# A four-layer chain of FFNs and mixers: the shared chunks of block 3 run behind their tile runs, and the next routing comes one pair nearer

**Profile.** The page is one execution under the profiler, slowest core; times in us unless marked ns, Lnnn a source line. Parts: engine busy times, 40 slices in busy tenths (PEclk is TensorE's granted clock), DMA queues, the critical chain, the costliest instruction groups (busy, mean ns, idle before and its releaser), DMA issues.

```text
span 1337.3 us, 20230 instructions
## 1 busy us (share of the span) xinstructions
PE 1125.8 (84%) x6055; PEld 923.5 (69%) x6055; DVE 737.8 (55%) x2323; ACT 531.4 (40%) x1010; POOL 593.8 (44%) x575
## 2 busy tenths in 40 slices
PE   4999997588888998998355499999999767799994
PEld 3786774366677886776343389999756455799994
DVE  4763365545635564347534265667877565455554
ACT  3422343365534432344231144444424225466663
POOL 3580243231213222134777601676714777007775
PEclk9799998899988999999577799999999868899997
DMA  9622434930000044762422376888601222569997
GB/s 319 268 84 71 141 116 138 330 111 1 0 1 32 33 179 164 272 221 95 142 99 101 105 240 201 275 274 263 185 1 56 103 105 103 158 201 286 290 292 230
DMA packets 125158, 210.08 MB, mean 157 GB/s; under 512 B 15280, under 2 KB 104752, under 8 KB 123184
## 3 DMA queue, kind: packets, MB, share of 16 engines
q1 hardware_dynamic: 100480, 141.64, 31.7%
q0 software_dynamic: 24576, 67.14, 16.2%
HBM read 129.56 MB, written 101.19 MB: 173 GB/s over the span
## 4 chain that ended last, share of the span: by engine, by line
PE 54%; POOL 16%; issue 11%; DVE 9%; DMA 5%; ACT 4%; SPq 0%; POOLq 0%; ACTq 0%; DVEq 0%
PE ps L885 16%; POOL xd L622 13%; PE ps L907 7%; PE ps L792 5%; PE ps L852 5%; PE ps L804 4%; PE ps L864 3%; PE ps L1040 3%; POOL G L637 2%; PE ps L1174 2%; PE ps L1047 2%; DMA xd_in<-xd 1%; DMA G<-yd,slot_of 1%; DMA xd<-xnt,slot_of 1%; PE ps L901 1%
## 5 line engine op out<-in xcount | busy, mean ns | idle before, releaser
L637 POOL DMA_INDIRECT G<-yd,slot_of x256 | 251.2, 981 | 324.8 <-DMA yd<-yo 253.2
L622 POOL DMA_INDIRECT xd<-xnt,slot_of x256 | 254.0, 992 | 158.5 <-issue 76.6
L885 PE MATMUL ps<-WE,xT 128*128 x1016 | 189.8, 330 | 0.6 <-issue 0.2
L2008 DVE TENSOR_TENSOR hid<-hid,ps 128x192 f32<-128x192 f32 (+2 forms) x168 | 65.4, 390 | 188.1 <-ACT hid L1471 187.8
L885 PEld LDWEIGHTS ps<-WE,xT 128*128 128x128 f32 x1016 | 164.4, 192 | 2.2 <-issue 1.9
L1442 ACT ACTIVATE xT<-ps 128x512 f32<-128x512 f32 (+1 forms) x168 | 99.0, 590 | 142.3 <-PE ps L852 141.9
L1987 DVE SCALAR_TENSOR_TENSOR XT<-G,wt,XT 128x256 f32<-128x256 f32 x256 | 123.7, 488 | 54.8 <-DMA G<-yd,slot_of 45.6
L852 PE MATMUL ps<-ident,xd_in 128*128 128x128 f32 x664 | 102.5, 277 | 31.0 <-DMA xd_in<-xd 26.5
L1311 ACT ACTIVATE S<-ps 128x512 f32<-128x512 f32 (+1 forms) x72 | 42.7, 594 | 208.9 <-PE ps L792 204.3
L1471 ACT ACTIVATE hid<-ps 128x192 f32<-128x192 f32 (+2 forms) x168 | 60.5, 360 | 163.1 <-PE ps L885 163.0
L852 PEld LDWEIGHTS ps<-ident,xd_in 128*128 128x128 f32 x664 | 81.6, 143 | 43.7 <-issue 27.1
(11 more groups left out here) (243 smaller groups left out, 2191.0 us busy)
## 6 DMA issues: line engine op xcount, KB each, us to landing
xd_in<-xd SPq DMA_DIRECT2D x164, 256.0 KB, 4.2
yd<-yo SPq DMA_DIRECT2D x164, 256.0 KB, 3.3
WE<-w SPq DMA_DIRECT2D x8, 1280.0 KB, 7.2
W0E<-w0e SPq DMA_DIRECT2D x2, 4864.0 KB, 23.7
xd<-xnt,slot_of POOLq DMA_INDIRECT x256, 2.4
G<-yd,slot_of POOLq DMA_INDIRECT x256, 4.1
XT<-x_in SPq DMA_DIRECT2D x4, 512.0 KB, 5.8
out<-XT SPq DMA_DIRECT2D x16, 128.0 KB, 3.5
```

Source lines behind the costliest of these rows:

```text
L622: nc.gpsimd.indirect_dma_start(xd[f // 2][:, :], bass.IndirectOffsetOnAxis(ap=slot_of[:, t, k:k + 1], axis=0), xnt[:, t, :], None).then_in ...
L637: nc.gpsimd.indirect_dma_start(G[:, n % G_RING, :], None, yd[f // 2][0:min(ly.early[t][k] * 2, ly.TILES) * P, :], bass.IndirectOffsetOnAxi ...
L885: last = mm(dst, xT[:, q % 2, a, k, :], flat[:, bass.ds(expert[2 * q + a] + k * 2 * ly.H, 2 * ly.H)], start=(k == 0), stop=(k == KD - 1))
L2008: tt(hid[:, q % 2, 0:m, 0:ly.H], hid[:, q % 2, 0:m, 0:ly.H], src, ALU.mult).then_inc(TL.hid, 1)
```

**Starting point.**

- median of 3 runs: 1339.93 us
- the profiled execution, its own time: 1339.11 us
- its span in the trace: 1337.3 us
- TensorE matmuls, busy: 1125.8 us (84%)
- VectorE, busy: 737.8 us (55%)
- GpSimd, busy: 593.8 us (44%)
- ScalarE, busy: 531.4 us (40%)
- chain that ended last, by engine: TensorE 54%, GpSimd 16%, issue 11%, VectorE 9%, DMA 5%, ScalarE 4%

**Computes.**

```python
x = x + 0.5 * ffn0(layernorm(x))     # 8 experts, top 2, width 176; shared width 352
x = x + mix0(layernorm(x))           # RWKV-like time and channel mixing
x = x + 0.5 * ffn0(layernorm(x))     # the same weights again
x = x + 0.5 * ffn1(layernorm(x))     # 32 experts, top 6, width 96; shared width 192
x = x + attn1(layernorm(x))          # linear attention with rotary embedding
x = x + 0.5 * ffn1(layernorm(x))

def ffn(x):                          # layernorm before each step in the kernel
    w, chosen = top_k(scores(x @ gate_w), K)
    routed = sum over chosen e of w[e] * (silu(x @ wg[e]) * (x @ wu[e])) @ wd[e]
    return routed + (silu(x @ sg) * (x @ su)) @ sd
```

**Modification.** LATE is 3: the three shared chunks of block 3 of FFN 0 leave the preparation and run in the first step of the mixing; those of FFN 1 ("d0") leave DRAIN and run first in prepare2, among the routing of FFN 2. Their x operand is made from a turn of its own, or lies in memory that stays free. W0E is reloaded in two parts, the first (3 of 8 experts) as soon as the mixing is done with that memory. FFN 1 ranks its block 3 two chunks sooner. FFN 2's first two blocks are routed one pair sooner, GpSimd's order of gathers and scatters is changed, GpSimd also splits WS1 ahead of the first gather, and VectorE adds gathered rows one pair nearer. Of the eight loads of WE five go out at pairs 4 to 8 and three behind the tile run. FFN 2's chunks alternate between two sets of PSUM banks.

```diff
+LATE = 3
+X2_RING = 3
...
-            add(("s", f, b), ("s1", "s3")[f - 2], f, b, SH1, (2,) if f == 2 else (2, 6))
+            add(("s", f, b), ("s1", "s3")[f - 2], f, b, SH1, (2, 6))
...
-DRAIN = [ch for b in range(NB) for ch in RUN["s", 1, b][0]]
+DRAIN = [ch for b in range(LATE) for ch in RUN["s", 1, b][0]]
...
+        XH[0, LATE] = XH[1, 1]
...
             sp.wait_ge(CK.gu, RUN["c", 3][0][-1].i + 1)
+            sp.wait_ge(A0.crm, NB)
+            sp.dma_start(W0E[:, 0:3, :], w0e[:, 0:3, :]).then_inc(w0e_in, 16)
             sp.wait_ge(CK.gu, RUN["s", 1, 1][0][-1].i + 1)
             sp.wait_ge(F_NORM[1].lo, 2)
             sp.wait_ge(RT.logits, 4 + 2)
-            sp.wait_ge(A0.crm, NB)
-            sp.dma_start(W0E[:], w0e).then_inc(w0e_in, 16)
+            sp.dma_start(W0E[:, 3:, :], w0e[:, 3:, :]).then_inc(w0e_in, 16)
             sp.wait_ge(CK.sum, GROUP["c", 3] + 1)
             def next_weights(i):
-                if i == 1:
-                    sp.wait_ge(CK.sum, GROUP["s", 1, 3] + 1)
+                if i == 4:
+                    sp.wait_ge(CK.sum, GROUP["s", 1, LATE - 1] + 1)
                     sp.wait_ge(RT.logits, 4 + 4)
-                if i % 2 == 1 and i < 17:
-                    g = i // 2
-                    n = 4 * LY[1].EW
-                    sp.dma_start(WE[:, g * n:(g + 1) * n], w1[g]).then_inc(w1_in, 16)
+                    for c in range(SH1):
+                        sp.dma_start(WS1_RAW[:, c, 1, :], wsh1[c]).then_inc(sh1_in, 16)
+                if 4 <= i < 9:
+                    expert_weights((2, 3, 4, 5, 7)[i - 4])
+            def expert_weights(g):
+                n = 4 * LY[1].EW
+                sp.dma_start(WE[:, g * n:(g + 1) * n], w1[g]).then_inc(w1_in, 16)
             tiles(1, next_weights)
+            sp.wait_ge(CK.sum, GROUP["s", 1, 3] + 1)
+            for g in (0, 1, 6):
+                expert_weights(g)
...
-            for t in range(10):
+            pool.wait_ge(sh1_in, 16 * SH1)
+            for c in range(SH1):
+                split(SPLIT1 + c, WS1_RAW[:, c, 1, :], WS1, 2 * c * EWS, EWS)
+            for t in range(4):
                 gather(1, t)
-                if t in (3, 7):
-                    inverse(F_NORM[2], t // NT)
+            inverse(F_NORM[2], 0)
+            for t in range(4, 8):
+                gather(1, t)
             scatter_tile(2, 0)
+            inverse(F_NORM[2], 1)
+            gather(1, 8)
+            gather(1, 9)
+            scatter_tile(2, 1)
             gather(1, 10)
-            scatter_tile(2, 1)
             gather(1, 11)
+            scatter_tile(2, 2)
             gather(1, 12)
-            scatter_tile(2, 2)
+            scatter_tile(2, 3)
+            scatter_tile(2, 4)
             for t in range(13, TT):
                 gather(1, t)
-            for t in range(3, TT):
+            for t in range(5, TT):
                 scatter_tile(2, t)
...
             def first_prepare():
-                chunks = [ch for b in range(NB) for ch in RUN["s", 0, b][0]]
+                chunks = [ch for b in range(LATE) for ch in RUN["s", 0, b][0]]
...
             def route_ahead(i):
+                if i in (12, 16):
+                    route_turn(i // 4 - 3)
+            def route_between(i):
+                if i in (12, 16):
+                    route_logits(i // 4 - 3)
                 if i in (13, 17):
-                    route_turn(i // 4 - 3)
...
             def prepare2():
+                held = RUN["s", 1, LATE][0]
+                gate_up(held[0], taken_over(held[0]))
+                pe.wait_ge(TL.y, PAIR0[2])
                 route_turn(2)
+                gate_up(held[1], taken_over(held[1]))
                 route_logits(2)
+                down(held[0])
+                gate_up(held[2], taken_over(held[2]))
+                down(held[1])
                 route_rank(2)
-                shared(2, 0)
+                down(held[2])
...
+            late = RUN["s", 0, LATE][0]
+            def late_chunk(k):
+                gate_up(late[k], taken_over(late[k]))
             def lead_out():
                 pe.wait_ge(A0.sg, 1)
                 project(0, WV, M[0], A0.pv, A0.mv)
+                pe.wait_ge(TL.y, PAIR0[1])
+                turn(F_NORM[0], LATE, xnt, B_BANK)
                 to_rows(0, WO, M[1], A0.po, A0.wm, A_BANK)
+                late_chunk(0)
...
                             turn(T2_NORM, b2, xnt, B_BANK)
+                            if s == 1:
+                                late_chunk(1)
...
                             project(b1, WR, M[1], A0.pr, A0.mr)
+                            if s == 1:
+                                down(late[0])
...
                             project(b1, WV, M[0], A0.pv, A0.mv)
+                            if s == 1:
+                                late_chunk(2)
+                                down(late[1])
...
                             to_rows(b2, WCR, M[2], A0.psr, A0.crm, B_BANK)
+                            if s == 1:
+                                down(late[2])
                         lagging(LAG)
...
-                    if d == 7:
+                    if d == 5:
                         rank(1, NB - 1, A_BANK + 1)
...
             def route_beside(i):
-                if i in (11, 15, 19):
-                    route_stats((i - 11) // 4)
+                if i in (10, 14):
+                    route_stats((i - 10) // 4)
+                if i == 19:
+                    route_stats(2)
...
-            m = tiles(1, 2, 3, route_beside, route_ahead, route_between)
+            m = tiles(1, 2, 2, route_beside, route_ahead, route_between, NB - 1)
             prepare2(m)
```

More of the change, by code:

```diff
@@ L98, in add @@
         group[0] += 1
-    for b, banks in enumerate(((2, 2, 6), (2, 6, 2), (6, 2, 6), (2, 6, 2))):
+    for b, banks in enumerate(((2, 2, 6), (2, 6, 2), (6, 2, 6), (2, 2, 2))):
         add(("s", 0, b), "s0", 0, b, SH0, banks)
@@ L234, in program @@
         for b in range(NB):
-            XH[0, b] = sb(f"XH0_{b}", [P, 2, KD, BT], F32R, r2_at + b * 8192)
+            if b < LATE:
+                XH[0, b] = sb(f"XH0_{b}", [P, 2, KD, BT], F32R, r2_at + b * 8192)
             XP[b] = sb(f"XP{b}", [P, KD, BT], F32, r2_at + b * 8192 + 4096)
@@ L276, in program @@
         HL1 = inside("HL1", [P, 2, 2, BT], F32R)
-        stage1 = inside("stage1", [P, SH1, EWS], F32)
-        early_ring = [inside(f"XHe{i}", [P, 2, KD, BT], F32R) for i in range(2)]
+        early_ring = [inside(f"XHe{i}", [P, 2, KD, BT], F32R) for i in range(X2_RING)]
         for b in range(NB):
-            XH[2, b] = early_ring[b % 2]
+            XH[2, b] = early_ring[b % X2_RING]
         assert upto[0] <= tb_at
@@ L299, in program, with route_banks @@
         ROUTE, TURN2 = 4, 5
+        def route_banks(b):
+            return (TURN2, ROUTE) if b < 2 else (A_BANK, A_BANK + 1)
         TX, TGU, THT, TY = 0, 1, 3, 7
@@ L317, in down_bank @@
             return A_BANK + 1 if twofold(f, q) and q % 2 else 3
-        S_of = {"s0": S0, "c": S0, "s1": S1, "s3": S3}
-        HL_of = {"s0": HL0, "c": HL0, "s1": HL1, "s3": HL3}
+        S_of = {"s0": S0, "c": S0, "d0": S1, "s1": S1, "s3": S3}
+        HL_of = {"s0": HL0, "c": HL0, "d0": HL1, "s1": HL1, "s3": HL3}
         def halves(ch):
-            if ch.kind == "s0":
+            if ch.kind in ("s0", "d0"):
                 at = lambda part, a, n: W0S[:, (2 * ch.c + part) * CW0 + a:(2 * ch.c + part) * CW0 + a + n]
@@ L871, in up @@
                         if f < 2:
[L872 removed]
+                            pe.wait_ge(w0e_in, (16, 48)[f])
                         else:
@@ L996, in route_turn @@
                     pe.wait_ge(RT.score, NB * 2 + b)
-                turn(F_NORM[2], b, xnt, TURN2)
+                if b >= 2:
+                    pe.wait_ge(RT.slots, NB * 2 + b)
+                turn(F_NORM[2], b, xnt, route_banks(b)[0])
             def route_logits(b):
@@ L1003, in route_logits @@
                     for k in range(KD):
-                        last = mm(ps[:, TURN2, a * E:(a + 1) * E], X2[b][:, k, a * P:(a + 1) * P], graw[1][:, k, :], start=(k == 0), stop=(k == KD - 1))
+                        last = mm(ps[:, route_banks(b)[0], a * E:(a + 1) * E], X2[b][:, k, a * P:(a + 1) * P], graw[1][:, k, :], start=(k == 0), stop=(k == KD - 1))
                 last.then_inc(RT.logits, 1)
@@ L1009, in route_rank, with chunk @@
                     pe.wait_ge(RT.slots, NB * 2 + b)
-                rank(2, b, ROUTE)
+                rank(2, b, route_banks(b)[1])
             def route_ahead(i):
-                if i in (13, 17):
+                if i in (12, 16):
                     route_turn(i // 4 - 3)
             def route_between(i):
+                if i in (12, 16):
+                    route_logits(i // 4 - 3)
                 if i in (13, 17):
-                    route_logits(i // 4 - 3)
-                if i in (14, 18):
                     route_rank(i // 4 - 3)
             def prepare2():
```

(158 more changed lines are left out.)

28 lines of the change are left out of this document (9 added, 19 removed).

**Effect.** Run time went down by 2.6%.

The kernel after the change takes 1304.48 us, median of 10 runs (1298.87 to 1310.08), against 1340.08 us before in the same session (10 runs, 1336.34 to 1345.15). The ratio is 0.9735, with a 95% interval of 0.9711 to 0.9759: 35.6 us less, faster. The forecast was 1314 us, 1299 to 1329.

What follows compares the result with a forecast made beforehand. TensorE's shared chunks were taken to bound the kernel before the first and second tile runs, GpSimd after the second; 4 + 11 + 11 = 26 us off 1340 gave 1314 us, range 1299 to 1329.

Steps and rivals of the forecast that it cites:

- The chunks out of the first preparation: Ahead of the first tile run: three chunks, 12.6 us, leave the preparation; counted as 11 us gained.
- The step that failed: First step of the mixing: the chunks moved there were charged 7 us despite TensorE's 19.4 idle us in 70.
- Ahead of the second tile run: Before the second tile run: three chunks leave and block 3 is ranked earlier, as needed; counted as 11 us gained.
- the moved chunks would cost nothing behind the second tile run: After the second tile run, where GpSimd bounds the kernel: the held chunks go in there at no cost.
- The stretch where GpSimd sets the end: After the second tile run: six scatters and four gathers fill part of 16.19 idle us; 11 us gained.
- The way to the other side: Packed loads and earlier gathers delay routing about 15 us, mixing chunks cost 12.6 and more: about 1345 us; slower, chance 0.06.
- 4 + 11 + 11 = 26: Forecast gain in us: first preparation net of the mixing charge, second preparation, GpSimd stretch after the second tile run.
- the last term: The GpSimd stretch between the second and third tile runs, forecast to gain 11 us.

**Why the prediction was right in the main, and where it was too low.**

**The main cause.** The kernel is 35.6 us faster (1340.08 to 1304.48 us) because work left three stretches that set the end and went where the engine that took it was waiting. With the three late chunks of the first FFN put back ahead of its tile run the kernel took 1317.69 us, with the three held chunks of the second put back 1315.68, and with the old routing pair and the old GpSimd order together 1314.48. Against 1304.48 that is 13.2, 11.2 and 10.0 us, 34.4 together: nearly the whole gain, and the parts add.

**The chunks out of the first preparation: right, slightly too small.** Three chunks at 4.2 us were counted as 12.6 and taken as 11, because the map of experts might have less to hide behind. The first tile run starts 12.84 us sooner (110.67 to 97.83), and between the last chunk and the tile run's first turn lie 1.3 us, as before: the map was not in the way.

**The step that failed: 7 us charged for the same chunks in the mixing.** The prediction had TensorE's 19.4 idle us in 70 before it, and still charged 7 us because the queues are in order and VectorE and ScalarE get work too. Nothing bore it out: from the mixing's first projection to rows to the first shared chunk of the second FFN it is 228.9 us with the chunks (228.9 to 229.5 in the five traces that have them there), 229.6 in the kernel that has only them put back and 229.6 before (227.04 to 456.63). The same 60 us of the first step, before and after, in two answers of the trace (stretch, its length, busy time of TensorE, its weight loads, VectorE, ScalarE and GpSimd, clock, DMA share, GB/s):

```profile
227.04:287.02 59.98, 40.55 (x143) 26.98 (x143) 28.69 (x59) 24.60 (x42) 12.52 (x7) 0.85 0.84 280
```

```profile
214.05:274.03 59.98, 51.74 (x216) 38.05 (x217) 34.83 (x67) 30.30 (x49) 12.93 (x7) 0.90 0.85 280
```

At the end of each the same projection begins. TensorE took in 11.2 us more, VectorE 6.1 and ScalarE 5.7, and the stretch is no longer. That step is a relay: operations of one block's mixing wait for another engine in turn (in the rows below TensorE waits 4.53 us for ScalarE, then 3.18 for VectorE), so every engine has gaps, and the chunks' pieces were placed in the queue positions where those gaps lie. Where a piece does stand in the way a little, part of it comes back through the clock. TensorE's timelines, before and after, at the same projection:

```profile
239.92 1.97 PE L736 MATMUL ps<-ident,xnt 128*128 128x128 f32 x8 [4.53 <-ACT xnt L1292]
245.07 5.42 PE L1040 MATMUL ps<-M,WSQ 128*128 128x512 f32 x8 [3.18 <-DVE M L2168]
```

```profile
227.14 1.97 PE L758 MATMUL ps<-ident,xnt 128*128 128x128 f32 x8 [3.25 <-ACT xnt L1357]
228.76 4.87 PE L814 MATMUL ps<-XH,W0S 128*128 128x512 f32 x12
233.47 3.59 PE L1090 MATMUL ps<-M,WSQ 128*128 128x512 f32 x8
```

Before, the eight matmuls of the projection follow a wait and take 5.42 us; after, they follow the late chunk and take 3.59. From the turn of rows to the projection's end it is 10.6 us before and 9.9 after, with a whole chunk inside.

**Ahead of the second tile run: right.** It was said that the last scatter and the chunks ended together and that both had to move, worth 11 us; the list of chunks became 11.9 us shorter, from its first chunk to the tile run. With the chunks moved and the ranking of block 3 late the kernel took 1316.83 us, with the ranking early and the chunks not moved 1315.68. Each half alone leaves the other chain in place and loses 11 to 12 us.

That the moved chunks would cost nothing behind the second tile run, where GpSimd sets the end, was right too. TensorE's timeline after, at the start of the third tile run:

```profile
733.34 1.09 PE L874 MATMUL ps<-ident,xd_in 128*128 128x128 f32 x4 [26.51 <-DMA xd_in<-xd]
```

With the chunks in that stretch TensorE still waits 26.51 us for the last rows, and from the second tile run's start to the third's it is 235.0 us, against 234.2 in the kernel with the chunks put back.

**The stretch where GpSimd sets the end: near in size, partly by luck.** Six scatters (about 8 us) and four gathers (about 5 us) were to fill GpSimd's 16.19 idle us ahead of the second inverse (GpSimd's small step in the normalisation of block 1, behind which the rest of its list stands), less some waiting of gathers: 11 us. 9.94 came, and 10.0 went when the routing and the order were undone. But no gather moved ahead of that inverse: the lists of GpSimd have eight between the two inverses before and after, and the next four follow the second in both. What came in place of the 5 us is the inverse itself, for which the prediction had no price of its own: it starts 85.9 us behind the tile run's start, 90.0 before. The list behind it is 5.9 us shorter, for the six scatters. Undone one after the other, the order of the list has 6.3 us and the routing with the adds 6.2.

Together that is 2.6 us more than came, and another part of the change may cost that much here: while the three weight loads left for behind the tile run land, four scatters wait 3.4 us in sum beyond their usual 0.30 us each, because the kernel lets only four be in flight. GpSimd's timeline after:

```profile
648.50 0.96 POOL L635 DMA_INDIRECT xd<-xnt,slot_of  x1 [1.23 <-DMA xd<-xnt,slot_of]
651.16 1.01 POOL L635 DMA_INDIRECT xd<-xnt,slot_of  x1 [1.69 <-DMA xd<-xnt,slot_of]
```

The loads are issued up to 643.7 us, and the DMA share is 0.82 from 645 to 660 us against 0.34 and 0.28 around it; before, no load of WE was issued behind 577.3 us and there was no such wait. In all six traces with the moved loads the last is issued somewhere from 636.2 to 661.2 us, the first delayed scatter starts 5 to 8 us behind it, and 3.0 to 3.4 us are lost. That the loads cause it is read from these times; no run put them back.

**The way to the other side did not open.** The prediction's rival was a slower kernel, about 1345 us: the five weight loads packed into pairs 4 to 8 and the earlier gathers were to stall the second tile run and delay the routing by about 15 us, and the chunks in the mixing were to cost their whole 12.6. The chunks cost nothing, as shown. With the old routing and those same loads the second run's up matmuls span 106.7 us (500.46 to 607.20), as before the change (106.2). The changed kernel needs 109.8, and 109.1 with GpSimd's old order, so those 3 us go with the nearer routing and adds, not with the loads; and the second inverse comes 4.1 us sooner behind the tile run's start, not 15 later.

The sum: 4 + 11 + 11 = 26 was forecast, 12.84 + 12.75 + 9.94 = 35.5 came. Of the 9.5 us between them 7.8 are the mixing, charged at 7 where it and the first tile run together became 0.8 shorter, 1.8 the first preparation and 0.9 the second; the last term takes 1.1 back.

**What to carry to other kernels.**

Before charging work that moves into a stage, look at whether that stage is a relay between engines: if every engine waits for another there, and the moved pieces can be placed at the waits, they may cost nothing (here 11.2 us of matmuls in 60 us without a longer stage). Where two chains end together ahead of a stage, move both or neither; one alone gave nothing here. On a queue that is full to the end of its stage, work of the same queue that can run ahead of its last wait is worth nearly its whole duration (here 6.3 us for six scatters of 1.27).

**What the runs showed of the hardware that was not expected.**

TensorE's clock follows what it did before, and extra work can speed up its neighbours. In the mixing eight matmuls of 128x512 took 5.42 us after a wait and 3.59 us after an added chunk; the granted clock of the stretches around them was 0.59 before (239.92 to 250.50 us) and 0.72 after (227.14 to 237.10). In the kernel with the late ranking TensorE stood idle for 8.75 us ahead of the second tile run; its granted clock in the next 7.55 us was 0.50, the lower of the two levels (1.2 GHz), and the first eight up matmuls took 4.94 us. In the changed kernel, without that wait, they took 2.63 us at 1.00. The Trainium skill says in "TensorE: Matmul & The Clock Gate", Part 1 (The HAM clock gate), that "the default state is throttled, and activity releases the throttle"; both pairs of rows agree. A wait ahead of a stage therefore cost more than its length here: 2.3 us on the first eight up matmuls.

In most rows of GpSimd's timeline one indirect scatter of 128 rows of 256 floats holds GpSimd for 0.97 us and the next follows 0.30 us later, while its data lands after 2.4 us in the median (2.5 in the stretch with the three weight loads). The Trainium skill's page "Perfetto Trace Analysis" says in "DMA Instruction — SWDGE (GPSIMD)" that the profile's end of such an instruction is that of descriptor generation and not of the data's movement; the two durations agree with it. So it is the engine's 1.27 us per scatter that filled the stretch ahead of the third tile run: its 96 scatters alone make about 96 x 1.27 = 122 us of the 148.4 from the start of the first of them (579.40) to that of the last (727.83).
